# Two of eight experts' second layers in whole fp32 operands, and an earlier activation table load, in an attention + mixture-of-experts kernel

## The diff under test

Expert 0's and expert 7's second layers are now plain fp32 matmuls: `w2_sb` and the whole hidden values, without parts. Their hidden values get one Gelu, `w2` is split only for experts 1 to 6, and expert 7's weighed hidden values go to SBUF as they are. Chunk (2, 1) is subtracted on VectorE, not GpSimd. TensorE's first layer of expert 3 waits only for expert 0's Gelu, and the transpose of the routing weights stands behind its first chunk, not ahead of it. The Gelu table load is issued before the second norm's last scaling, which VectorE now does (`norm2(3)`); the routing's scratch is in SBUF, and its first step is ahead of the second `xn2_hi`.

```diff
-    LO_ON_POOL = [(2, 1), (3, 1), (4, 1), (5, 1)]
+    LO_ON_POOL = [(3, 1), (4, 1), (5, 1)]
     WX = P + E
+    AHEAD_WEIGHED = [7]
+    WHOLE = [0] + AHEAD_WEIGHED
+    SPLIT = [e for e in range(E) if e not in WHOLE]
+
+    BIAS_JOINS = {7: 2}
+
+    W2_PARTS = [(1, 2), (2, 4), (4, 6), (6, 7)]
...
+        scratch = sb("scratch", [P, 6, OWN, E])
...
-        OUTPUTS = [(e, slice(0, HW)) for e in range(E - 1)]
-        OUTPUTS += [(E - 1, slice(h * HW // 2, (h + 1) * HW // 2)) for h in range(2)]
-        y_ps = [bank[b] for b in (4, 7, 4, 7, 4, 7, 6, 3, 1)]
+        WEIGHED_AFTER = [e for e in range(E) if e not in AHEAD_WEIGHED]
+        y_ps = [bank[b] for b in (7, 4, 7, 4, 7, 4, 1)]
+
+        sum_ps = [bank[6], bank[3]]
...
             def split_w2(n):
                 pool.wait_ge(s["w2_in"], 16)
-                g.tensor_copy(w2_hi[:, part(n)], w2_sb[:, part(n)]).then_inc(w2_hi_done[n], 1)
-                lower_weights(w2_sb, w2_hi, w2_lo, w2_hi_done, "w2_lo_done", n)
+                g.tensor_copy(w2_hi[:, part2(n)], w2_sb[:, part2(n)]).then_inc(w2_hi_done[n], 1)
+                lower_weights(w2_sb, w2_hi, w2_lo, w2_hi_done[n], "w2_lo_done", part2(n))
...
-            lo(2, 1)
             lo(3, 1)
             add(0)
             lo(4, 1)
             add(1)
             lo(5, 1)
-            for e in range(2, E - 2):
+            for e in range(2, 6):
                 add(e)
...
-            act.wait_ge(s["rstd2_done"], 2)
-            norm2(3)
             A.preload_act_table_set(GELU_TABLES)
 
-            def gelu(i, c):
-                act.wait_ge(s["h_done"], i * FC + c + 1)
-                h, bias = h_ps[i % 3][c][:, :], smalls_sb[:, B1 + i * FC + c:B1 + i * FC + c + 1]
-                A.activation(hidden_hi[:, i, c, :], h, ACT.Gelu, bias=bias).then_inc(s["hi_done"], 1)
-                whole = hidden[:, LO_ON_POOL.index((i, c)), :] if (i, c) in LO_ON_POOL else h
-                A.activation(whole, h, ACT.Gelu, bias=bias).then_inc(s["gelu_done"], 1)
-
-            act.wait_ge(s["small_in"], 16)
+            def bias1(i, c):
+                return smalls_sb[:, B1 + i * FC + c:B1 + i * FC + c + 1]
+
             def gelu0(h):
                 act.wait_ge(s["h_done"], h + 1)
                 for c in range(FC):
-                    bias = smalls_sb[:, B1 + c:B1 + c + 1]
-                    upper = A.activation(hidden_hi[:, 0, c, cols(2 * h, 2)], h0_ps[h][c], ACT.Gelu, bias=bias)
-                    whole = A.activation(h0_ps[h][c], h0_ps[h][c], ACT.Gelu, bias=bias)
-                upper.then_inc(s["hi_done"], 1)
-                whole.then_inc(s["gelu_done"], 1)
-
+                    last = A.activation(hidden_whole[:, 0, c, cols(2 * h, 2)], h0_ps[h][c], ACT.Gelu, bias=bias1(0, c))
+                last.then_inc(s["gelu_done"], 1)
+
+            def gelu(i, c):
+                act.wait_ge(s["h_done"], i * FC + c + 1)
+                h = h_ps[i % 3][c][:, :]
+                A.activation(hidden_hi[:, SPLIT.index(i), c, :], h, ACT.Gelu, bias=bias1(i, c)).then_inc(s["hi_done"], 1)
+                whole = hidden[:, LO_ON_POOL.index((i, c)), :] if (i, c) in LO_ON_POOL else h
+                A.activation(whole, h, ACT.Gelu, bias=bias1(i, c)).then_inc(s["gelu_done"], 1)
+
+            def gelu_in_place(i, c):
+                act.wait_ge(s["h_done"], i * FC + c + 1)
+                h = h_ps[i % 3][c][:, :]
+                A.activation(h, h, ACT.Gelu, bias=bias1(i, c)).then_inc(s["gelu_done"], 1)
+
+            act.wait_ge(s["small_in"], 16)
             gelu0(0)
             act.wait_ge(s["gaps_done"], 1)
             A.activation(tanh_gaps[:, :, :], gaps[:, :, :], ACT.Tanh, scale=0.5).then_inc(s["tanh_done"], 1)
             gelu0(1)
-            for i, c in chunks[FC:-FC]:
+            for i, c in split_chunks:
                 gelu(i, c)
-
-            for c in range(FC):
-                act.wait_ge(s["h_done"], LAST * FC + c + 1)
-                h = h_ps[LAST % 3][c][:, :]
-                A.activation(h, h, ACT.Gelu, bias=smalls_sb[:, B1 + LAST * FC + c:B1 + LAST * FC + c + 1]).then_inc(s["gelu_done"], 1)
-            for c in range(FC):
-                act.wait_ge(s["hidden_weighed"], c + 1)
-                copy(hidden_hi[:, LAST, c, :], h_ps[LAST % 3][c][:, :]).then_inc(s["hi_done"], 1)
+            for i in AHEAD_WEIGHED:
+                for c in range(FC):
+                    gelu_in_place(i, c)
...
+            norm2(3)
             router_logits(2)
-            dve.wait_ge(s["xn2_act"], 2)
             router_logits(3).then_inc(s["logits_done"], 1)
-            dve.wait_ge(s["xn2T_done"], 2)
-            V.tensor_copy(xn2_hi[:, cols(2, 2)], xn2T_ps[1]).then_inc(s["xn2_hi_done"], 1)
-            normed_lo(1)
...
             sorted_logits = step(last)
+            dve.wait_ge(s["xn2T_done"], 2)
+            V.tensor_copy(xn2_hi[:, cols(2, 2)], xn2T_ps[1]).then_inc(s["xn2_hi_done"], 1)
+            normed_lo(1)
...
-            def weigh_hidden(c):
-                dve.wait_ge(s["gelu_done"], LAST * FC + c + 1)
-                dve.wait_ge(comb_in[LAST], 16)
-                h = h_ps[LAST % 3][c][:, :]
-                V.tensor_tensor(h, h, combine_all[:, LAST, :], ALU.mult).then_inc(s["hidden_weighed"], 1)
-
-            def lo0(h):
-                dve.wait_ge(s["gelu_done"], h + 1)
+            def lo(i, c):
+                dve.wait_ge(s["gelu_done"], i * FC + c + 1)
+                n = SPLIT.index(i)
+                V.tensor_tensor(hidden_lo[:, n, c, :], h_ps[i % 3][c][:, :], hidden_hi[:, n, c, :].bitcast(F32), ALU.subtract)\
+                    .then_inc(s["lo_dve"], 1)
+
+            def weigh_hidden(i, c):
+                dve.wait_ge(s["gelu_done"], i * FC + c + 1)
+                dve.wait_ge(comb_in[i], 16)
+                V.tensor_tensor(hidden_whole[:, WHOLE.index(i), c, :], h_ps[i % 3][c][:, :], combine_all[:, i, :], ALU.mult)\
+                    .then_inc(s["hidden_weighed"], 1)
+
+            def weigh(e):
+                dve.wait_ge(comb_in[e], 16)
+                dve.wait_ge(s["y_done"], e + 1)
+                V.scalar_tensor_tensor(weighted_y[:, e, :], y_ps[e][:, :], smalls_sb[:, B2 + e:B2 + e + 1],
+                                       combine_all[:, e, :], ALU.add, ALU.mult).then_inc(bias_base.get(e, s["weighed"]), 1)
+
+            def join_bias(i):
+                e = BIAS_JOINS[i]
+                dve.wait_ge(comb_in[i], 16)
+                dve.wait_ge(bias_base[e], 1)
+                V.scalar_tensor_tensor(weighted_y[:, e, :], combine_all[:, i, :], smalls_sb[:, B2 + i:B2 + i + 1],
+                                       weighted_y[:, e, :], ALU.mult, ALU.add).then_inc(s["weighed"], 1)
+
+            def finish(h):
                 t = cols(2 * h, 2)
-                V.tensor_tensor(hidden_lo[:, 0, :, t], bank[1 + h][:, :].rearrange("p (c n) -> p c n", c=FC),
-                                hidden_hi[:, 0, :, t].bitcast(F32), ALU.subtract).then_inc(s["lo_dve"], 1)
-
-            def lo(i, c):
-                if i == LAST:
-                    dve.wait_ge(s["hi_done"], i * FC + c + 1)
-                else:
-                    dve.wait_ge(s["gelu_done"], i * FC + c + 1)
-                V.tensor_tensor(hidden_lo[:, i, c, :], h_ps[i % 3][c][:, :], hidden_hi[:, i, c, :].bitcast(F32), ALU.subtract)\
-                    .then_inc(s["lo_dve"], 1)
-
-            def weigh(n):
-                e, t = OUTPUTS[n]
-                dve.wait_ge(comb_in[e], 16)
-                dve.wait_ge(s["y_done"], n + 1)
-                V.scalar_tensor_tensor(weighted_y[:, e, t], y_ps[n][:, t], smalls_sb[:, B2 + e:B2 + e + 1],
-                                       combine_all[:, e, t], ALU.add, ALU.mult).then_inc(s["bias_base" if n == 2 else "weighed"], 1)
-
-            def last_bias():
-                dve.wait_ge(comb_in[LAST], 16)
-                dve.wait_ge(s["bias_base"], 1)
-                V.scalar_tensor_tensor(weighted_y[:, 2, :], combine_all[:, LAST, :], smalls_sb[:, B2 + LAST:B2 + LAST + 1],
-                                       weighted_y[:, 2, :], ALU.mult, ALU.add).then_inc(s["weighed"], 1)
-
-            def finish(h):
-                n = LAST + h
-                t = OUTPUTS[n][1]
-                dve.wait_ge(s["y_done"], n + 1)
-                dve.wait_ge(s["added"], E)
-                V.tensor_tensor(acc[:, t], y_ps[n][:, t], acc[:, t], ALU.add)\
+                dve.wait_ge(s["sum_done"], h + 1)
+                dve.wait_ge(s["added"], 1 + len(WEIGHED_AFTER))
+                V.tensor_tensor(acc[:, t], sum_ps[h][:, t], acc[:, t], ALU.add)\
                     .then_inc(s[("halves_first", "halves_second")[h]], 1)
 
             dve.wait_ge(s["combT_ps_done"], 1)
             V.tensor_scalar(combineT[:, :], combT_ps, 0.5, None, ALU.mult).then_inc(s["combT_done"], 1)
-            lo0(0)
             dve.wait_ge(s["x1T_done"], 2)
             V.tensor_tensor(acc[:, :], x1T_ps[:, :], x_boT[:, :], ALU.add).then_inc(s["added"], 1)
-            lo0(1)
```

(127 more changed lines are left out.)

## The computation

```python
# x: (4, 1024, 128); each core owns 512 tokens
x = x + attention(layernorm(x), wq, wk, wv, wo, bo)      # 16 heads, linear attention with elu + 1
x = x + moe(layernorm(x), router_w, w1, b1, w2, b2)

# moe: E = 8 experts, F = 256 hidden, K = 2; T tokens of 128
logits = einsum('th,eh->te', x, router_w)
topk_logits, topk_idx = top_k(logits, 2)
combine = zeros(T, E).at[arange(T)[:, None], topk_idx].add(softmax(topk_logits))
hmid = gelu(einsum('th,efh->etf', x, w1) + b1[:, None, :])   # exact gelu
y = einsum('etf,ehf->eth', hmid, w2) + b2[:, None, :]
out = einsum('eth,te->th', y, combine)
```

## The kernel as it stood

| | |
|---|---|
| time, median of 3 | 51.51 us (51.01 to 51.57) |
| profiled execution | 50.95 us, span 49.1 us on the page's core, 49.2 us on core 0 |
| PE busy | 42.0 us (86%) |
| ACT busy | 32.2 us (65%) |
| DVE busy | 32.0 us (65%) |
| POOL busy | 34.6 us (70%) |

### Profiler output for the unedited kernel

How to read it: one execution, slowest core, us unless ns; L and a number is a source line. 1 busy time by engine, 2 the same in 40 slices (tenths; PEclk the granted TensorE clock), 3 DMA queues, 4 the chain that set the end, 5 groups by cost and what they waited for, 6 DMA issues and landing times.

```text
span 49.1 us, 796 instructions; the slowest of 8 cores (48.1 to 49.2 us)
## 1 busy us (share of the span) xinstructions
PE 42.0 (86%) x235; PEld 34.8 (71%) x235; DVE 32.0 (65%) x109; ACT 32.2 (65%) x71; POOL 34.6 (70%) x47
## 2 busy tenths in 40 slices
PE   1999989999999978999928999999999999968000
PEld 1899749999788943999814887887788778847000
DVE  2305984970056668769689750923799999996910
ACT  3600777563637885999999999999999944500000
POOL 1820069999999999999999509199999487487000
PEclk9999999999999999999999999999999999999999
DMA  0099898999500000000000025238996000000033
GB/s 0 22 278 284 131 192 227 293 360 380 247 7 13 0 0 0 0 0 7 0 0 13 8 87 158 102 122 295 292 375 243 25 13 0 0 0 0 7 112 102
DMA packets 2501, 5.40 MB, mean 110 GB/s; under 512 B 288, under 2 KB 960, under 8 KB 2240
## 3 DMA queue, kind: packets, MB, share of 16 engines
q1 hardware_dynamic: 2496, 5.34, 34.6%
HBM read 5.06 MB, written 0.28 MB: 109 GB/s over the span
## 4 chain that ended last, share of the span: by engine, by line
ACT 40%; PE 34%; DVE 9%; issue 4%; POOLq 3%; POOL 3%; DVEq 1%
ACT hidden_hi L421 15%; ACT bank L423 9%; PE bank L680 5%; ACT hidden L423 5%; PE bank L715 4%; PE bank L722 4%; ACT hidden_hi L430 3%; PE bank L694 3%; ACT bank L431 3%; POOLq L51 3%; POOL acc L319 3%; DVE bank L605 3%; PE bank L683 3%; ACT bank L445 2%; PE bank L758 2%
## 5 line engine op out<-in xcount | busy, mean ns | idle before, releaser
L289 POOL TENSOR_TENSOR w_lo<-w_sb,w_hi 128x512 fp32r<-128x512 f32 x8 | 10.2, 1278 | 0.6
L421 ACT ACTIVATE hidden_hi<-bank,smalls_sb 128x512 fp32r<-128x512 f32 x12 | 9.5, 794 | 0.0
L319 POOL TENSOR_TENSOR acc<-acc,weighted_y 128x512 f32<-128x512 f32 x6 | 7.8, 1294 | 1.9 <-DVE weighted_y L625 1.0
L809 PE MATMUL bank<-xn_hi,w_hi 128*128 128x256 f32 (+1 forms) x22 | 7.8, 355 | 1.3 <-DVE hidden_lo L610 1.2
L618 DVE TENSOR_TENSOR hidden_lo<-bank,hidden_hi 128x512 fp32r<-128x512 f32 x10 | 6.7, 678 | 2.9 <-ACT bank L423 2.9
L810 PE MATMUL bank<-xn_hi,w_lo 128*128 128x256 f32 (+1 forms) x22 | 7.3, 333 | 0.0
L813 PE MATMUL bank<-xn_lo,w_hi 128*128 128x256 f32 (+1 forms) x22 | 7.1, 332 | 0.0
L313 POOL TENSOR_TENSOR hidden_lo<-hidden,hidden_hi 128x512 fp32r<-128x512 f32 x4 | 5.2, 1288 | 2.8 <-ACT hidden L423 2.8
L839 PE MATMUL bank<-hidden_hi,w_hi 128*128 128x512 f32 (+1 forms) x18 | 6.6, 372 | 0.0
L840 PE MATMUL bank<-hidden_hi,w_lo 128*128 128x512 f32 (+1 forms) x18 | 6.6, 370 | 0.0
L809 PEld LDWEIGHTS bank<-xn_hi,w_hi 128*128 128x128 f32 x22 | 4.1, 188 | 2.9 <-DVE hidden_lo L610 1.9
(11 more groups left out here) (126 smaller groups left out, 91.5 us busy)
## 6 DMA issues: line engine op xcount, KB each, us to landing
combine_all<-combine_dram SPq DMA_DIRECT2D x8, 256.0 KB, 8.4
w_sb<-w1T SPq DMA_DIRECT2D x1, 1024.0 KB, 8.7
w_sb<-w2T SPq DMA_DIRECT2D x1, 1024.0 KB, 10.7
x_sb<-x_tok SPq DMA_DIRECT2D x2, 256.0 KB, 3.5
out<-acc SPq DMA_DIRECT2D x2, 128.0 KB, 1.8
w_attn_sb<-w_attn SPq DMA_DIRECT2D x1, 192.0 KB, 4.9
smalls_sb<-smalls SPq DMA_DIRECT2D x1, 80.0 KB, 5.2
wk_sb<-wkT SPq DMA_DIRECT2D x1, 64.5 KB, 3.8
```

Source lines behind the costliest of these rows:

```text
L289: g.tensor_tensor(lo[:, part(n)], whole[:, part(n)], hi[:, part(n)].bitcast(F32), ALU.subtract)\
L319: g.tensor_tensor(acc[:, :], acc[:, :], weighted_y[:, e, :], ALU.add).then_inc(s["added"], 1)
L421: A.activation(hidden_hi[:, i, c, :], h, ACT.Gelu, bias=bias).then_inc(s["hi_done"], 1)
L809: T.matmul(dst, w1_hi[:, chunk(i, c)], xn2_hi[:, t], start=True, stop=False)
```

## On the chip

Run time went up by 5.1%.

The changed kernel took 53.98 us (median, 53.74 to 55.23) against 51.53 us before; the ratio is 1.051, 95% interval 1.033 to 1.069. It is slower by about 5%, where 49.9 us was forecast. In the profiled executions the cores' spans were 48.1 to 49.2 us before and 49.8 to 52.0 us after. Medians take all timed executions of a set, while ratios with an interval compare only those in which no die ran slower than the other at a lower clock and that were within 1.5% of the kernel's fastest.

A forecast was written before the change was run, and what follows sets the result against it. TensorE was taken to bound the expert stage: 19.1 us of work from 25.45 us, ending near 44.6 us. The halves would follow from about 44.5 instead of 46.12 us, 1.6 us off: 49.9 us, between 49.3 and 50.8 us.

The forecast's parts named there:

- the routing's timing: Routing weights ahead of TensorE's transpose: no delay or wait priced; only 0.2 us for the transpose itself.
- the sum: TensorE from expert 3's first layer at 25.45 us: matmuls and transpose take 19.1 us, ending near 44.6 us.
- The step that ScalarE would be a microsecond earlier: ScalarE loses four half-width Gelus, starts its table load some 0.4 us earlier; expert 1's Gelu about a microsecond sooner.
- The matmul terms: Experts 0 and 7's second layers: 0.86 us per whole fp32 matmul, 1.72 us instead of 1.41 us per layer.
- The rival named with 52.1 us: Later transpose lands broadcast weights 0.8 us later; held PSUM banks erase the gain, 52.1 us; no separate chance given.
- The tail term: At the end, the last halves follow TensorE directly from about 44.5 us instead of 46.12 us: 1.6 us off.

## Looking back

### Why the prediction was wrong

**The main cause of the measured outcome.** The change moved the routing's small scratch tiles from PSUM to SBUF. VectorE's routing steps then read two operands from SBUF while GpSimd was splitting weights in SBUF, and a step issued beside a GpSimd instruction lasted until that one ended: four steps of 128x32 elements took 0.42 to 1.28 us instead of 0.2 us. The routing weights came 1.95 us later on core 7, counted from the second norm's scale. TensorE waited for them at their transpose (0.96 us) and again where late weighing kept a PSUM bank (1.32 us), 2.3 us together, and its last product ended 2.1 us later than with the scratch in PSUM (26.3 against 24.2 us, counted from the second norm's scale). Shown from three sides: with the scratch in PSUM (and the routing's first step behind the second `xn2_hi` and `xn2_lo` again, as they share its bank) the otherwise changed kernel took 51.60 us, not 53.98; with the scratch in SBUF but GpSimd held back until the routing was done it took 51.69 us, with steps of 0.18 us; and the kernel before with nothing but the scratch in SBUF took 56.5 us, not 51.34. How the slowdown against the kernel before divides is less closed: with the scratch in PSUM the kernel took 51.60 us beside 51.34 us on one chip and had a ratio of 1.024 (1.017 to 1.030) on another, where the changed kernel itself was not measured.

The Trainium skill, SBUF — State Buffer, section "Who interferes with whom", says that a VectorE instruction with two SBUF inputs contends with a GpSimd instruction that reads SBUF, and that one with at most one SBUF input (outside the 2-port modes) doesn't. By that rule the trace agrees in both directions: 0.18 to 0.20 us beside the same GpSimd instructions with one operand in PSUM, up to 1.28 us with both in SBUF.

**The step that failed: the routing's timing, taken as unchanged.** The forecast gave the scratch's move to SBUF no price, though it listed the move among the changes; it isn't in the sum at all. The sum had TensorE dense from expert 3's first layer on, with 0.2 us for the transpose of the routing weights and no wait for them. In its place the runs showed the weights 1.95 us later and TensorE standing 0.96 and 1.32 us for them.

**The step that ScalarE would be a microsecond earlier failed with it.** The table load started about 0.4 us earlier, as forecast (0.22 us after the second norm's scale instead of 0.62). But on ScalarE the tanh of the routing stands between the two halves of expert 0's Gelu, and it waited 3.05 us for the routing's gaps. Expert 1's Gelu came 6.24 us after the second norm's scale instead of 4.97 us, later and not earlier. Even with the scratch in PSUM it came only 0.65 us earlier (4.32 us), as ScalarE then still waited 1.12 us for the gaps. This term was bounded by VectorE all along.

**The matmul terms were right.** A whole fp32 matmul of 512 columns was estimated at 0.86 us. In the changed kernel, on core 7, expert 0's second layer starts at 27.40 us, and the second matmul behind it at 29.35; less one step of 0.23 us, the layer took 1.72 us, as forecast. Expert 3's first layer started 1.25 us earlier, counted from the second norm's scale (4.65 us behind it on core 7, 5.90 before), where 1.2 was forecast. With the scratch in PSUM TensorE needed about 19.5 us from there to its end (24.68 to 44.2 us, the last four matmuls taken as 0.43 us each from 42.47 us), where the sum said 19.1; 0.25 us of the difference is a wait for a bank at 40.96 us.

**The rival named with 52.1 us was real, but it isn't what made the kernel slow.** It said that the transpose behind expert 3's first chunk would make the broadcast weights 0.8 us late and cost the whole gain, 2.2 us over the forecast. With the scratch in PSUM the weights left for DRAM 0.7 us later from that alone. On one chip the ratio to the kernel before was then 1.024 with the late transpose and 0.994 with the early one, about 1.5 us; the medians of all executions, 51.70 and 51.30 us, differ by 0.4 us only. So the delay was sized about right, and its price in time is open between these two. The forecast did not work out when the broadcasts land and which wait ends there. Their landing varies by core, and the slowest core sets the time.

**The tail term was too large.** The forecast had the last halves follow TensorE directly, and so start 1.6 us earlier. In the kernel with the scratch in PSUM core 7, which waited for no broadcast, ends like this:

```profile
38.13 5.57 POOL L334 TENSOR_TENSOR acc<-acc,weighted_y 128x512 f32<-128x512 f32 x4
...
42.47 1.89 PE L859 MATMUL bank<-hidden_whole,w_sb 128*128 128x256 f32 x8
42.74 0.75 DVE L628 SCALAR_TENSOR_TENSOR weighted_y<-bank,smalls_sb,combine_all 128x512 f32<-128x512 f32 x1 [1.16 <-PE bank L852]
43.80 0.69 DVE L670 TENSOR_TENSOR acc<-acc,weighted_y 128x512 f32<-128x512 f32 x1 [0.31 <-POOL acc L334]
44.59 0.76 DVE L642 TENSOR_TENSOR acc<-bank,acc 128x256 f32<-128x256 f32 x2
```

TensorE had the first half's product at about 43.3 us (two matmuls of 0.43 us from 42.47 us), and the halves started at 44.59 us. Between them stand VectorE's weighing of expert 6's output and its last whole addition, which GpSimd's last four additions, 5.57 us in a row behind its last subtraction, released 0.31 us late. So the halves followed VectorE's own chain and not TensorE. Counted from the second norm's scale, they started at 24.63 us instead of 25.33: 0.7 us of gain, and not 1.6.

With both faults taken out, the scratch in PSUM and the transpose early, four of twelve executions took 50.07 to 50.38 us, by which the ratio is 0.994 (0.990 to 0.999), where 3% had been forecast. Over all twelve the median was 51.30 us beside 50.71 us for the kernel before, so no gain is left there.

### What to carry to other kernels

A tile's memory is part of an instruction's price: before moving scratch between PSUM and SBUF, list which VectorE instructions then have two SBUF inputs and what GpSimd runs beside them, and treat each as able to last until the GpSimd instruction ends. Follow small chains (routing, statistics) to everything that waits for them, here a tanh in ScalarE's queue, a transpose in TensorE's and a broadcast through DRAM, since a delay at their head can come back larger on the slowest core (0.7 us as up to 1.5 us here). When an engine is relieved, look in its queue for the next instruction that waits for someone else before counting the time as gained.

### What the runs showed of the hardware

A stand of TensorE cost more than itself where it was long. With nothing but the scratch moved in the kernel before, the granted clock of core 7 was 0.50 (1.2 GHz) after 3.40 us without a matmul, and matmuls of 512 columns started 0.43 us apart for some 4 us, until about 33.4 us, instead of 0.235 us. After stands of 0.97 and 1.32 us on the same core, in the kernel before and in the changed one, the clock stayed at 1.00.

How long a blocked VectorE step took followed the GpSimd instruction beside it: steps of the same 128x32 elements took 0.42, 0.63, 0.79 and 1.28 us, each ending 0.05 us after a GpSimd instruction ended.
